# Product-key layer: similarities and first sort in halves, second unit scaled ahead of the first sort, softmax weights summed over sorted values

## The edit

The similarities of a tile are signalled per half (8 groups, one PSUM bank each). VectorE does maximum and replacement on the first half and then on the second; the second round of maxima still covers all 16 groups at once. TensorE writes half j of the next tile as soon as half j of this one has been replaced. Before the loops, the scaling values of the second unit of tiles (`last_scale(1)`) are computed ahead of the first sort and not behind it, and ScalarE normalizes unit 0 before it takes the deviation of unit 1. The sum of the weights is no longer taken over the 50 masked candidates: GpSimd subtracts the maximum from the 16 sorted sums per head (`shift_sorted`), ScalarE takes their exponential, and VectorE sums these 8 x 16 values. GpSimd's `scale` waits for the mask as well as for the inverse.

```diff
--- before.py
+++ after.py
@@ -912,14 +912,14 @@
                 left2=[D, PK_HEADS, CAND], left3=[D, PK_HEADS, CAND], top2=[D, PK_HEADS, TOPK],
                 shifted=[D, PK_HEADS, CAND], others=[D, PK_HEADS, CAND], masked=[D, PK_HEADS, CAND],
                 scaled=[D, PK_HEADS, CAND], quarter=[D, PK_HEADS // 2, CAND], pair=[D, PK_HEADS // 4, CAND],
-                total=[D, PK_HEADS], inverse=[D, PK_HEADS], gwt=[CAND, D]).items()})
+                sorted=[D, PK_HEADS, TOPK], total=[D, PK_HEADS], inverse=[D, PK_HEADS], gwt=[CAND, D]).items()})
         sim_ps = s.ps("sim", [D, GROUPS, N_KEYS])
         xd_ps, wide_ps = s.ps("xd", [CAND, CH]), s.ps("wt", [D, CH])
         wt_ps = wide_ps[0:CAND, :]
         out_ps = s.ps("out", [D, CH])
         ev_ps, p_ps = s.ps("ev", [D, CH]), [s.ps(f"p{x}", [D, CH]) for x in range(2)]
         S = {n: s.sem(n) for n in ("sims_ready xd_ready top_a cut_a top1_done "
-                                   "cand_ready gelu_ready top_b cut_b top_c cut_c shifted exp_ready lowered others_ready masked "
+                                   "cand_ready gelu_ready top_b cut_b top_c cut_c shifted exp_ready sorted_ready sorted_exp lowered others_ready masked "
                                    "total inverse scaled quartered paired wt_ready gwt_ready out_ready copied stored "
                                    "eps_set centre_set nred_ready q_gamma_ready mixer_ready mixer_stored x_ready u_ready xu_stored "
                                    "base_added sq_done var_done root_done inv_done y_done turned ev_stored raw_ready p_ready "
@@ -978,6 +978,14 @@
                     P.tensor_tensor(B["shifted"][:], B["cand"][:], B["top2"][:, :, 0:1].broadcast_to([D, PK_HEADS, CAND]),
                                     ALU.subtract).then_inc(S["shifted"], 1)
 
+                def shift_sorted(n):
+                    B = buf[n % 2]
+                    pool.wait_ge(S["top_c"], n + 1)
+                    if n >= 2:
+                        pool.wait_ge(S["total"], n - 1)
+                    P.tensor_tensor(B["sorted"][:], B["top2"][:], B["top2"][:, :, 0:1].broadcast_to([D, PK_HEADS, TOPK]),
+                                    ALU.subtract).then_inc(S["sorted_ready"], 1)
+
                 def lower(n):
                     B = buf[n % 2]
                     pool.wait_ge(S["cut_c"], n + 1)
@@ -991,13 +999,13 @@
                     pool.wait_ge(S["exp_ready"], n + 1)
                     pool.wait_ge(S["others_ready"], n + 1)
                     if n >= 2:
-                        pool.wait_ge(S["total"], n - 1)
                         pool.wait_ge(S["scaled"], n - 1)
                     P.tensor_tensor(B["masked"][:], B["shifted"][:], B["others"][:], ALU.subtract).then_inc(S["masked"], 1)
 
                 def scale(n):
                     B = buf[n % 2]
                     pool.wait_ge(S["inverse"], n + 1)
+                    pool.wait_ge(S["masked"], n + 1)
                     if n >= 2:
                         pool.wait_ge(S["quartered"], n - 1)
                     P.tensor_tensor(B["scaled"][:], B["masked"][:],
@@ -1025,6 +1033,7 @@
                 candidates(1)
                 for n in range(TT):
                     shift(n)
+                    shift_sorted(n)
                     lower(n)
                     mask(n)
                     scale(n)
@@ -1093,14 +1102,13 @@
                     mm.then_inc(S["norm_turned"], 1)
 
                 def sims(n):
-                    if n:
-                        pe.wait_ge(S["cut_a"], n)
                     pe.wait_ge(S["ev_stored"], EV["norm", unit_of[n]] + 1)
                     sim = flat(sim_ps[:])
                     for j in range(2):
-                        mm = nc.tensor.matmul(sim[:, j * CH:(j + 1) * CH], xn[:, tile(n)], w[:, j * CH:(j + 1) * CH],
-                                              start=True, stop=True)
-                    mm.then_inc(S["sims_ready"], 1)
+                        if n:
+                            pe.wait_ge(S["cut_a"], 2 * (n - 1) + j + 1)
+                        nc.tensor.matmul(sim[:, j * CH:(j + 1) * CH], xn[:, tile(n)], w[:, j * CH:(j + 1) * CH],
+                                         start=True, stop=True).then_inc(S["sims_ready"], 1)
 
                 def down(n):
                     if n:
@@ -1258,8 +1266,8 @@
                 deviation(1)
                 root(1)
                 last_deviation(0)
+                normalize(0)
                 last_deviation(1)
-                normalize(0)
                 normalize(1)
                 keep_mixed(1, wide_ps, out_ps)
                 gelu(0)
@@ -1276,6 +1284,8 @@
                         last_deviation(3 + n // 8)
                     act.wait_ge(S["shifted"], n + 1)
                     nc.scalar.activation(B["shifted"][:], B["shifted"][:], ACT.Exp).then_inc(S["exp_ready"], 1)
+                    act.wait_ge(S["sorted_ready"], n + 1)
+                    nc.scalar.activation(B["sorted"][:], B["sorted"][:], ACT.Exp).then_inc(S["sorted_exp"], 1)
                     act.wait_ge(S["lowered"], n + 1)
                     nc.scalar.activation(B["others"][:], B["others"][:], ACT.Exp).then_inc(S["others_ready"], 1)
                     if n:
@@ -1342,17 +1352,19 @@
 
                 def rank_keys(n):
                     sim, (left, top) = sim_ps, (buf[n % 2][x] for x in ("left", "top"))
-                    dve.wait_ge(S["sims_ready"], n + 1)
                     if n >= 2:
                         dve.wait_ge(S["cand_ready"], n - 1)
-                    for g in range(GROUPS):
-                        x = V.max(top[:, g, 0:8], sim[:, g, :])
-                    x.then_inc(S["top_a"], 1)
-                    dve.wait_ge(S["top_a"], n + 1)
-                    for g in range(GROUPS):
-                        x = V.match_replace(left[:, g, :], top[:, g, 0:8], sim[:, g, :], -BIG)
-                    x.then_inc(S["cut_a"], 1)
-                    dve.wait_ge(S["cut_a"], n + 1)
+                    for j in range(2):
+                        half = range(j * GROUPS // 2, (j + 1) * GROUPS // 2)
+                        dve.wait_ge(S["sims_ready"], 2 * n + j + 1)
+                        for g in half:
+                            x = V.max(top[:, g, 0:8], sim[:, g, :])
+                        x.then_inc(S["top_a"], 1)
+                        dve.wait_ge(S["top_a"], 2 * n + j + 1)
+                        for g in half:
+                            x = V.match_replace(left[:, g, :], top[:, g, 0:8], sim[:, g, :], -BIG)
+                        x.then_inc(S["cut_a"], 1)
+                    dve.wait_ge(S["cut_a"], 2 * n + 2)
                     for g in range(GROUPS):
                         x = V.max(top[:, g, 8:16], left[:, g, :])
                     x.then_inc(S["top1_done"], 1)
@@ -1380,8 +1392,8 @@
 
                 def sum_weights(n):
                     B = buf[n % 2]
-                    dve.wait_ge(S["masked"], n + 1)
-                    V.reduce_sum(B["total"][:], B["masked"][:], AX_X).then_inc(S["total"], 1)
+                    dve.wait_ge(S["sorted_exp"], n + 1)
+                    V.reduce_sum(B["total"][:], B["sorted"][:], AX_X).then_inc(S["total"], 1)
                     dve.wait_ge(S["total"], n + 1)
                     if n >= 2:
                         dve.wait_ge(S["scaled"], n - 1)
@@ -1402,8 +1414,8 @@
                 mixed(0)
                 mixed(1)
                 last_scale(0)
+                last_scale(1)
                 rank_keys(0)
-                last_scale(1)
                 scale_heads(1)
                 rank_keys(1)
                 for n in range(TT):
```

## The computation

```python
q = (x @ W_q).reshape(b, n, 2, HEADS, DIM_KEY).transpose(2, 0, 1, 3, 4)      # HEADS 8, DIM_KEY 64
sim = jnp.einsum('pbnhd,hkpd->pbnhk', q, keys)                               # 2 x 8 groups of 64 keys
sx, ix = jax.lax.top_k(sim[0], TOPK)                                         # TOPK 16
sy, iy = jax.lax.top_k(sim[1], TOPK)
all_scores = (sx[..., :, None] + sy[..., None, :]).reshape(b, n, HEADS, TOPK * TOPK)
scores, pk_idx = jax.lax.top_k(all_scores, TOPK)
w_down = down_embed[pk_idx]
w_up = up_embed[pk_idx]
h = jnp.einsum('bnd,bnhkd->bnhk', x, w_down)
h = jax.nn.gelu(h, approximate=False)
h = jax.nn.softmax(scores, axis=-1) * h
return jnp.einsum('bnhk,bnhkd->bnd', h, w_up)
```

## Baseline

| quantity | value |
|---|---|
| median of 3 runs | 1627.68 us (1625.26 to 1628.14) |
| the profiled execution, its own time | 1627.09 us |
| its span | 1625.3 us |
| VectorE busy over the span | 1319.6 us (81%) |
| last stage in the span | from about 1352 us to the end |
| one maximum of a key group (MAX8, 128x8 from 128x64, from PSUM), mean | 204 ns |
| GpSimd addition of 128x128 elements, mean | 412 ns |
| ScalarE exponential of 128x400 elements, mean | 537 ns |

### Its profile

One profiled execution on the slowest core, in us unless ns is written; L12 is line 12 of the kernel. 1 busy time (PEld: TensorE's weight loads), 2 busy tenths in 40 slices (PEclk: granted clock), 3 DMA queues, 4 the chain that ended last, 5 costly groups with the idle time before them and its releaser, 6 DMA issues. The chain is left out here.

```text
span 1625.3 us, 30697 instructions
## 1 busy us (share of the span) xinstructions
PE 1179.2 (73%) x6943; PEld 723.2 (44%) x6948; DVE 1319.6 (81%) x7002; ACT 708.6 (44%) x1884; POOL 887.6 (55%) x1502
## 2 busy tenths in 40 slices
PE   4679986678777877879777777777777775555442
PEld 2134432233332322324667667666667674233221
DVE  4644465699998998975788888888888886899996
ACT  3522276655556456422533333333333333444431
POOL 1000001599898998974365656656566562344444
PEclk9879998679889898889555555555555556566655
DMA  3012121000000000007300000000000000000000
GB/s 94 7 30 68 49 60 31 10 0 1 1 0 0 1 1 0 1 16 137 40 0 6 3 3 6 0 6 0 6 6 0 6 0 7 2 4 6 6 6 7
DMA packets 75384, 25.60 MB, mean 16 GB/s; under 512 B 56916, under 2 KB 72775, under 8 KB 75111
## 3 DMA queue, kind: packets, MB, share of 16 engines
q1 hardware_dynamic: 75318, 24.93, 7.0%
HBM read 20.47 MB, written 4.19 MB: 15 GB/s over the span
## 5 line engine op out<-in xcount | busy, mean ns | idle before, releaser
L2605 DVE TENSOR_TENSOR_SCAN ls_st<-ls_a,ls_carry,ls_b_ps 128x512 f32<-128x512 f32 x192 | 233.9, 1256 | 27.2 <-ACT ls_a L2518 27.2
L2418 POOL TENSOR_TENSOR ls_qs<-ls_st,ls_qq 128x1024 f32<-128x1024 f32 x96 | 225.7, 2361 | 34.4 <-DVE ls_st L2605 19.4
L1985 ACT ACTIVATE tc_wb<-tc_state_ps 128x34 f32<-128x34 f32 x257 | 51.4, 200 | 323.8 <-PE tc_state_ps L1973 323.1
L2457 PE MATMUL ls_y_ps<-ls_qs,top_ident 128*128 128x512 f32 x384 | 186.6, 633 | 6.8 <-POOL ls_qs L2418 6.8
L2405 POOL TENSOR_TENSOR ls_a<-ls_sig,ls_nk 128x1024 f32<-128x1024 f32 x72 | 169.5, 2354 | 9.6 <-ACT ls_nk L2503 9.6
L2518 ACT ACTIVATE ls_a<-ls_a 128x1024 f32<-128x1024 f32 x96 | 100.9, 1055 | 160.9 <-POOL ls_a L2405 126.8
L1973 PE MATMUL tc_state_ps<-l1t_grad,l1t_up 128*64 128x17 f32 x1024 | 164.2, 268 | 0.0
L1973 PEld LDWEIGHTS tc_state_ps<-l1t_grad,l1t_up 128*64 128x64 f32 x1024 | 153.7, 227 | 0.0
L1961 PE MATMUL tc_p_ps<-tc_wb,l1t_ab 128*64 128x17 f32 x512 | 93.3, 263 | 75.5 <-DVE tc_wb L2061 72.5
L1821 POOL COPY l1t_raw<-l1t_kT 128x32 f32 (+1 forms) x65 | 13.7, 211 | 216.7 <-PE tc_state_ps L1973 216.7
L2457 PEld LDWEIGHTS ls_y_ps<-ls_qs,top_ident 128*128 128x128 f32 x384 | 80.6, 212 | 114.6 <-issue 98.4
(11 more groups left out here) (449 smaller groups left out, 3551.3 us busy)
## 6 DMA issues: line engine op xcount, KB each, us to landing
l_moe_w<-in_moe_w SPq DMA_DIRECT2D x34, 192.0 KB, 2.3
turned_scratch<-l1t_token SPq DMA_DIRECT2D x8, 256.0 KB, 3.6
l1t_rows<-turned_scratch SPq DMA_DIRECT2D x8, 256.0 KB, 5.4
emb_ids_i<-in_ids SPq DMA_DIRECT2D x1, 1024.0 KB, 5.1
l1t_raw<-in_cos SPq DMA_DIRECT2D x4, 256.0 KB, 3.6
l1t_tokens<-in_sin SPq DMA_DIRECT2D x4, 256.0 KB, 4.7
hidden_scratch<-l1t_zbar SPq DMA_DIRECT2D x8, 128.0 KB, 3.2
l1t_tokens<-hidden_scratch SPq DMA_DIRECT2D x8, 128.0 KB, 2.1
```

The lines of the kernel that those rows point to most:

```text
L2418: nc.gpsimd.tensor_tensor(qs[n % QS][:], st[n % ST][:], qq[:, 2 * p:2 * p + 2, :], ALU.mult).then_inc(S["qs_ready"], 1)
L2457: mm = nc.tensor.matmul(y_ps[:], ident[:], qs[n % QS][:, j, :], start=False, stop=(p == PAIRS_N - 1 and j == 1))
L2605: V.tensor_tensor_scan(st[n % ST][:, j, :], a_[p][:, j, :], b_ps[:, j, :], carry[:, k % NT, 2 * p + j:2 * p + j + 1], ALU.mult, ALU.add).t ...
```

## Measured

Change in run time: -0.82%.

| | before | after |
|---|---|---|
| median | 1626.56 us (1625.26 to 1628.14, 4 runs) | 1612.55 us (1611.41 to 1616.26, 4 runs) |
| profiled execution: its own time, its span | 1627.09 us, 1625.3 us | 1612.0 us, 1609.9 us |
| last stage, from VectorE's first sum in it to the end of the span | 271.6 us | 257.4 us |

The ratio is 0.9918, 95% interval 0.9900 to 0.9936: 13 us faster, between 10 and 16. The spans differ by 15.4 us, of which 1.2 us were there already when the last stage began (VectorE's first sum in it starts at 1353.69 us before and at 1352.48 us after) and have nothing to do with the change.

A forecast was written before the change was run, and what follows sets the result against it. VectorE was taken to bound the stage, busy 13.29 of 13.50 us per steady tile. Savings of 6.85 + 3.8 - 1.5 + 2.75 = 11.9 us took 1627.7 to 1615.8 us, range 1612.5 to 1619.5.

The forecast's parts named there:

- Start: Before the first two sorts: first maximum 2.75 us sooner and the second tile's 4.12 us wait gone, together 6.85 us saved.
- 4.1 us wait of the second tile: Start of the stage: the second tile's transposition no longer waits for scaling values behind the first sort, saving 4.12 us.
- Halves: Each tile's sort: one more hand-over between maximum and replacement, costing 0.11 us per tile, 1.5 us over 14 tiles.
- The way to a slower kernel that the prediction named: Hand-overs and TensorE and VectorE on different banks cost VectorE 1 us per tile, 16 us in all, 1632 us; slower 0.02.
- Middle: Steady tiles: shorter sum saves 0.27 us per tile, 3.8 us over 14, less 1.5 us for hand-overs: 2.3 us.
- extra GpSimd work: Per tile on GpSimd and ScalarE: under 1 us on engines that are half idle, should stay hidden.
- End: Last two tiles: about 1.9 us less waiting for the mask, and 0.85 us off the last chain, together 2.75 us.

## Review

### Why the prediction was right

It said 1615.8 us, in a range of 1612.5 to 1619.5 us, and faster with 0.95; the median is 1612.55 us. The terms it named were right in mechanism and near in size, but it left out 2.7 us that the middle of the stage gained: it had 11.9 us for a last stage that became 14.2 us shorter. That the median still lies in the range, by 0.05 us, is as good as luck, since the runs of this kernel differ by 4 us.

**Main cause.** The kernel gained 13 us, and most of that comes from the sum over 16 sorted weights per head instead of 50 masked ones: with the masked sum alone put back, and the first sort in halves and the new order before the loops kept, the last stage took 266.1 us instead of 257.4 (8.7 us of the 14.2 us that the whole change takes off it), and the kernel 1620.5 us instead of 1612.6 to 1613.2. In a single execution of the kernel before with the sorted sum alone put in, the stage took 261.7 us instead of 271.6. VectorE bounds the stage, busy 13.29 of 13.50 us of a tile, and the sum stands on it twice: by its own length (0.56 us before, 0.27 us after), and at the end, where it waited for the mask. The other part is the start: 6.7 us, all in front of or between the first two sorts. The halves' extra hand-overs take back about 1.9 us, and 1.0 us more comes from a wait that goes with TensorE's clock (below). That adds up to 14.5 us, 0.3 us more than the stage shows.

**Start: 6.85 us forecast, 6.7 us found.** The first maximum began 2.4 us sooner, reckoned from the start of the stage, where 2.75 us were forecast. The similarities began 0.7 us sooner and not 0.85, and the first half of them was there 2.1 us after that start, where the whole had taken 3.8 us: 1.7 us less and not 1.9. The scaling values of the second unit, now in front of the maximum, cost it nothing, since behind them VectorE still waited 0.68 us for the similarities. The 4.1 us wait of the second tile is gone. The prediction gave that wait to the new order; the two edits share it. With the old order alone put back the second tile waits 2.4 us and the stage is 3.7 us longer; with the whole sort alone put back the second tile waits 0.74 us and the stage is 1.1 us longer, of which 1.0 us is the wait that goes with the clock.

**Halves: nothing in the middle, as forecast.** VectorE never waits for similarities there, so TensorE's earlier start earns nothing, and the extra hand-over costs 0.14 us per tile (steady tile 13.35 us with halves, 13.21 us without), where 0.11 us were forecast. Over the tiles this gives back about 1.9 us of what the halves win at the start, 2.1 us beside the new order. So the halves by themselves are worth next to nothing here: about 0.1 us of the stage beside the new order, and 0.6 us beside the old one (261.1 us with halves, 261.7 us without). The way to a slower kernel that the prediction named, 1 us per tile for hand-overs and bank traffic, needed seven times that cost.

**Middle: 2.3 us forecast, 4.6 us found; here the prediction left something out.** Per tile the forecast was good (0.16 us; 0.15 us found). What it left out is that the new GpSimd operation changes which operation VectorE meets with a small multiplication, that of the scaling values of a unit of the norm. Before, that multiplication began 0.04 us after a GpSimd subtraction of 128x400 and took 0.84 us; now it meets the new one of 128x128 and takes 0.22 us. Three times 0.62 us is 1.9 us, of which the third place gives back 0.2 us without a cause that the profile names. With the new operation moved behind the long one, and nothing taken away, the multiplication took 0.84 us in all three places again. So the extra GpSimd work, which the prediction took to be hidden, made VectorE faster by standing where the long operation had stood.

The other 1.0 us is a wait of VectorE for ScalarE's deviation of unit 3, behind eight projections on TensorE. It goes with how late these projections end, and so with TensorE's granted clock, rather than with one part of the change. In the two kernels that had the wait (the one before and the one with the first sort whole) the projections ran at 1.2 GHz, took 3.78 us, and ended 5.9 and 6.0 us after VectorE had begun the weighting of tile 2; in the six traces without it they took 1.99 to 3.68 us and ended 3.5 to 5.2 us after it, among them one with the first sort whole (the sorted sum alone), where they ran at 2.4 GHz. What set the clock in each run was not tried, so this 1.0 us is not shown to be the change's.

**End: 2.75 us forecast, 2.9 us found.** The tile before the last waits 0.58 us instead of 2.51 us, so 1.9 us remained of that wait, as said, since GpSimd's extra 0.40 us comes before the sorted exponential. In the last tile the scaling begins 0.13 us after the end of the mask, where before it began 0.91 us after it, with sum and inverse in between: 0.8 us, where 0.85 us were forecast.

### What to carry to other kernels

Where one engine is full, read a change first by what it takes off that engine per tile and by the waits at both ends of the loop; giving its supplier an earlier start earns nothing in a stretch where it does not wait, and each extra hand-over has its price. When an operation is added on GpSimd, look at which VectorE operations with two SBUF inputs start beside it: here one of a few elements lasted as long as the GpSimd operation it met had left to run, 0.22 us beside a short one and 0.84 us beside a long one. And a reduction is worth taking over the shortest form of its data, above all if that form is ready before the long one.

### What the runs showed of the hardware

A VectorE tensor_tensor (elementwise, two inputs) of 128x4, both inputs in SBUF, takes 0.16 us alone, 0.22 us beside a GpSimd tensor_tensor with 0.20 us left, and 0.84 us beside one with 0.82 us left. In eight profiles, three places each, it always ended 0.02 us after the GpSimd operation. The Trainium skill, "GPSIMD Engine Reference", section "Key points", says that GpSimd shares its SBUF interfaces with VectorE and that contention arises with VectorE instructions with two SBUF inputs; the rows agree, and add that the whole remainder of the GpSimd operation is waited out. The reciprocal just ahead of it, of the same size and with one input, took 0.17 us in the kernel after although GpSimd's subtraction ran beside it from 1452.18 to 1452.58 us. The weighting's multiplication, which has one of its two inputs in PSUM, took 0.27 us with GpSimd busy beside it from start to end, and 0.28 us with GpSimd idle. And it holds for a long operation and in the other direction too (kernel after, timeline): the addition of 128x512 elements takes 0.69 us elsewhere and 1.00 us here, behind a GpSimd operation that ends at 1435.99 us, and the GpSimd subtraction that begins behind it takes 1.31 us instead of 0.86.

```profile
1434.72 1.27 POOL L957 TENSOR_TENSOR l1t_rows<-l1t_rows 128x512 f32<-128x512 f32 x1
...
1435.54 1.00 DVE L1328 TENSOR_TENSOR l1t_raw<-l1t_rows,l1t_qT 128x512 f32<-128x512 f32 x1
1435.95 1.31 POOL L978 TENSOR_TENSOR pk_shifted<-pk_cand,pk_top 128x400 f32<-128x400 f32 x1
1436.46 0.27 DVE L1407 TENSOR_TENSOR pk_gwt<-pk_wt_ps,pk_act_t 50x128 f32<-50x128 f32 x1
```

A wait of VectorE on its own semaphore is not free in a row of short operations: without a wait a maximum begins 0.07 to 0.08 us before the one ahead of it has ended; behind such a wait the next operation begins 0.03 us after that end; and a steady tile with one such wait more is 0.14 us longer. The Trainium skill, "VectorE: DVE Perf Modes", section "The DRAIN you can't avoid", measured that semaphores between copies cost nothing extra; for these operations the measurement differs, and decides. The same section also says that a next operation that nothing holds back starts earlier, which fits the overlap.
